# Building a lookup table from transposed rows with float32r products, ahead of a gather-and-gate loop

**Profile.** One profiled execution on the slowest core, in us unless ns is written; L12 is line 12 of the kernel. 1 busy time (PEld: TensorE's weight loads), 2 busy tenths in 40 slices (PEclk: granted clock), 3 DMA queues, 4 the chain that ended last, 5 costly groups with the idle time before them and its releaser, 6 DMA issues.

```text
span 1447.5 us, 28596 instructions
## 1 busy us (share of the span) xinstructions
PE 1403.3 (97%) x8602; PEld 1361.5 (94%) x8602; DVE 1099.2 (76%) x1954; ACT 973.9 (67%) x2054; POOL 867.8 (60%) x863
## 2 busy tenths in 40 slices
PE   7878799999999999999999999999999999999998
PEld 4555699999999999999999999999999999999998
DVE  5656477877777777877778777787777877777777
ACT  0000477777777777777777777777777777777776
POOL 1000677666666666666667666666666666666660
PEclk9999899999999999999999999999999999999999
DMA  8999899999999999999999999999999999999993
GB/s 292 394 404 374 286 360 371 346 329 349 336 336 336 331 338 330 326 344 338 335 324 342 337 336 334 332 342 328 331 344 327 335 333 337 333 337 336 337 337 113
DMA packets 180512, 482.38 MB, mean 333 GB/s; under 512 B 32128, under 2 KB 95168, under 8 KB 180480
## 3 DMA queue, kind: packets, MB, share of 16 engines
q0 software_dynamic: 65680, 322.93, 64.9%
q1 hardware_dynamic: 107312, 119.66, 25.7%
q10 hardware_dynamic: 7488, 39.39, 6.7%
HBM read 389.58 MB, written 92.27 MB: 333 GB/s over the span
## 4 chain that ended last, share of the span: by engine, by line
PE 91%; DMA 5%; SPq 1%; DVE 1%; issue 1%; POOL 0%; ACT 0%; ACTq 0%; POOLq 0%; DVEq 0%
PE gate_ps L318 59%; PE agg_ps L301 29%; DMA rows<-emb 3%; PE gate_ps L273 2%; DMA table<-rows 2%; SPq L181 1%; PE agg_ps L273 1%; SPq L182 1%; DMA bias_ih<-b_ih 1%; DVE rows L423 0%; DMA rows<-table,near_index 0%; PE agg_ps L257 0%; POOL rows L244 0%; DVE diff L483 0%; DVE result L489 0%
## 5 line engine op out<-in xcount | busy, mean ns | idle before, releaser
L244 POOL DMA_INDIRECT rows<-table,near_index x820 | 853.7, 1041 | 385.8 <-issue 218.8
L318 PE MATMUL gate_ps<-w_high,x_high 128*125 128x384 f32 x1640 | 593.6, 362 | 0.0
L318 PE MATMUL gate_ps<-w_high,x_low 128*125 128x384 f32 x1640 | 554.8, 338 | 0.0
L318 PE MATMUL gate_ps<-w_low,x_high 128*125 128x384 f32 x1640 | 551.1, 336 | 0.0
L301 PE MATMUL agg_ps<-adj,rows 125*128 125x150 f32 x3280 | 488.2, 291 | 8.6 <-DMA rows<-table,near_index 8.5
L301 PEld LDWEIGHTS agg_ps<-adj,rows 125*128 125x128 f32 x3280 | 465.3, 190 | 9.9 <-DMA rows<-table,near_index 9.8
L352 ACT ACTIVATE x_high<-agg_ps 128x500 fp32r<-128x500 f32 x410 | 244.2, 596 | 311.5 <-PE agg_ps L301 309.0
L370 ACT ACTIVATE rz<-gate_ps 125x512 f32<-125x512 f32 x410 | 245.0, 598 | 146.6 <-PE gate_ps L318 145.0
L464 DVE TENSOR_TENSOR new<-rz,rows 125x256 f32<-125x256 f32 x410 | 174.5, 426 | 194.8 <-ACT rz L370 182.1
L456 DVE TENSOR_TENSOR x_low<-agg_ps,x_high 128x500 fp32r<-128x500 f32 x410 | 279.0, 680 | 57.1 <-ACT x_high L352 15.7
L318 PEld LDWEIGHTS gate_ps<-w_low,x_high 128*125 128x125 f32 x1640 | 305.1, 186 | 0.0
(11 more groups left out here) (29 smaller groups left out, 159.6 us busy)
## 6 DMA issues: line engine op xcount, KB each, us to landing
out<-result SPq DMA_DIRECT2D x205, 256.0 KB
adj<-adjacency SPq DMA_DIRECT2D x548, 75.0 KB
table<-rows ACTq DMA_DIRECT2D x49, 768.0 KB, 5.8
rows<-table,near_index POOLq DMA_INDIRECT x820, 6.3
adj<-adjacency SPq DMA_DIRECT2D x274, 37.5 KB
emb_cols<-emb_t SPq DMA_DIRECT2D x49, 128.0 KB, 5.0
rows<-emb SPq DMA_DIRECT2D x49, 128.0 KB, 6.1
item<-items POOLq DMA_DIRECT2D x1, 432.0 KB, 7.2
```

The costliest lines, as they stand in the source:

```text
L244: pool.indirect_dma_start(out=rows[:, slot, q, :], out_offset=None, in_=table, in_offset=bass.IndirectOffsetOnAxis(ap=near_index[:, part, ...
L318: last = nc.tensor.matmul(pair[0:HALF, q * BANK:q * BANK + GATES * HIDDEN], x[:, x_slot, 2 * n + q, 0:HALF], w[:, n, :], start=False, stop ...
```

**Timings so far.**

| what | value |
|---|---|
| time, median of 3 runs | 1446.64 us (1444.11 to 1450.01) |
| time of the profiled execution | 1449.35 us |
| its span | 1447.5 us |
| busy TensorE, VectorE, ScalarE, GpSimd | 97%, 76%, 67%, 60% |
| moved by DMA | 482.38 MB, 333 GB/s over the span |
| 50 to 100 us: TensorE busy, DMA share, GB/s | 45.19 of 50 us, 1.04, 398 |
| 200 to 300 us: TensorE busy, DMA share, GB/s | 100.00 of 100 us, 1.03, 361 |
| granted TensorE clock, 130 to 160 us, 200 to 300 us | 0.75, 1.00 |

**Task.**

```python
hidden = emb[items]
n = A.shape[1]
input_in = jnp.matmul(A[:, :, :n], hidden @ w_in.T + b_in) + b_iah
input_out = jnp.matmul(A[:, :, n:], hidden @ w_out.T + b_out) + b_oah
inputs = jnp.concatenate([input_in, input_out], axis=2)
gi = inputs @ w_ih.T + b_ih
gh = hidden @ w_hh.T + b_hh
i_r, i_i, i_n = jnp.split(gi, 3, axis=2)
h_r, h_i, h_n = jnp.split(gh, 3, axis=2)
resetgate = jax.nn.sigmoid(i_r + h_r)
inputgate = jax.nn.sigmoid(i_i + h_i)
newgate = jnp.tanh(i_n + resetgate * h_n)
return newgate + inputgate * (hidden - newgate)
```

**Change tried.**

- The transposed copy of the embedding is no longer an input. Each tile is loaded once, as rows, into a buffer of its own (`emb_rows`, seven slots); TensorE transposes it (two 128x128 transposes) into PSUM.
- ScalarE rounds the transposed tile to float32r (`emb_high`), VectorE subtracts to get `emb_low`; the weights are split likewise. The product is three float32r terms instead of one fp32 product. PSUM for the products has three pairs of banks instead of four.
- ScalarE copies the embedding rows into the output buffer, which a DMA did before.
- The constant is summed behind the first tile.
- The first loads of the adjacency go out behind tile 20, the first copy of indices ahead of the wait for the stores, and the first gates ahead of the third aggregation. The split of the gate weights is moved into the tile loop.

```diff
             def load_emb(t):
                 s, r = t % TABLE_SLOTS, t // TABLE_SLOTS
                 if r > 0:
-                    sp.wait_ge(row_stored[s], 16 * r)
-                sp.dma_start(emb_cols[:, s, :], emb_t[t]).then_inc(emb_loaded[s], 16)
-                sp.dma_start(rows[:, s, :, H_AT:ROW], emb_v[t]).then_inc(emb_loaded[s], 16)
+                    sp.wait_ge(state_copied, t - TABLE_SLOTS + 1)
+                    sp.wait_ge(emb_transposed, t - TABLE_SLOTS + 1)
+                sp.dma_start(emb_rows[:, s, :, :], emb_v[t]).then_inc(emb_loaded[s], 16)
...
-            sp.wait_ge(zeroed, 2)
-            for s in range(0, ADJ_SLOTS * TRIO, TRIO):
-                load_adj(0, s)
+            for t in range(TABLE_TILES):
+                load_emb(t)
+                if t == ADJ_AT:
+                    sp.wait_ge(zeroed, 2)
+                    for s in range(0, ADJ_SLOTS * TRIO, TRIO):
+                        load_adj(0, s)
...
+            def load_index(r, s):
+                pool.tensor_copy(near_index[:, s // ROW_SLOTS, :],
+                                 index[:, bass.ds((r * BODY + s) * 2, 2 * ROW_SLOTS)])\
+                    .then_inc(near_index_ready, 1)
+
             pool.wait_ge(index_ready, 1)
+            load_index(0, 0)
             for s in range(TABLE_SLOTS):
                 pool.wait_ge(row_stored[s], 16 * (TABLE_TILES // TABLE_SLOTS))
...
+            def transpose_emb(t):
+                pe.wait_ge(emb_loaded[t % TABLE_SLOTS], 16 * (t // TABLE_SLOTS + 1))
+                if t >= 2:
+                    pe.wait_ge(emb_split, t - 1)
+                at = (t % 2) * BANK
+                for n in range(2):
+                    last = nc.tensor.transpose(agg_ps[:, at + n * 128:at + (n + 1) * 128],
+                                               emb_rows[:, t % TABLE_SLOTS, n, :], ident[:, :])
+                last.then_inc(emb_transposed, 1)
+
+            def linear(t):
+                pe.wait_ge(emb_split, t + 1)
                 for n in range(2):
                     u = 2 * t + n
-                    if u == 3:
+                    if u == PAIRS - 1:
                         pe.wait_ge(bias_gate_ready, 1)
-                    if u >= 4:
-                        pe.wait_ge(row_ready, u - 3)
+                    if u >= PAIRS:
+                        pe.wait_ge(row_ready, u - PAIRS + 1)
                     for b in range(2):
-                        last = nc.tensor.matmul(table_ps[u % 4][:, b * BANK:b * BANK + PART],
-                                                emb_cols[:, s, n * 128:(n + 1) * 128],
-                                                w_tab_sb[:, b * PART:(b + 1) * PART], start=True, stop=True)
+                        for k, (x, w) in enumerate(((emb_high, w_tab_high), (emb_high, w_tab_low),
+                                                    (emb_low, w_tab_high))):
+                            last = nc.tensor.matmul(table_ps[u % PAIRS][:, b * BANK:b * BANK + PART],
+                                                    x[:, t % 2, n * 128:(n + 1) * 128],
+                                                    w[:, b * PART:(b + 1) * PART], start=(k == 0), stop=(k == 2))
                     last.then_inc(linear_done, 1)
+
+            pe.wait_ge(ident_loaded, 16)
+            transpose_emb(0)
+            transpose_emb(1)
+            pe.wait_ge(w_tab_high_ready, 1)
+            pe.wait_ge(w_tab_low_ready, 1)
+            linear(0)
+            sum_const()
+            for t in range(1, TABLE_TILES):
+                if t + 1 < TABLE_TILES:
+                    transpose_emb(t + 1)
+                linear(t)
...
+                if is_first(r) and s == 0:
+                    gates(r, s)
+                    aggregate(*ahead)
+                    return
...
+            def store_rows(t):
                 s = t % TABLE_SLOTS
                 act.wait_ge(row_ready, 2 * (t + 1))
+                act.wait_ge(state_copied, t + 1)
                 act.dma_start(table_v[t], rows[:, s, :, :]).then_inc(row_stored[s], 16)
+
+            for t in range(TABLE_TILES):
+                s, at = t % TABLE_SLOTS, (t % 2) * BANK
+                act.wait_ge(emb_transposed, t + 1)
+                if t >= 2:
+                    act.wait_ge(linear_done, 2 * (t - 1))
+                nc.scalar.activation(emb_high[:, t % 2, :], agg_ps[:, at:at + TABLE_TILE], ACT.Copy)\
+                    .then_inc(emb_high_ready, 1)
+                if t >= TABLE_SLOTS:
+                    act.wait_ge(row_stored[s], 16 * (t // TABLE_SLOTS))
+                nc.scalar.activation(rows[:, s, :, H_AT:ROW], emb_rows[:, s, :, :], ACT.Copy)\
+                    .then_inc(state_copied, 1)
+                if t >= 2:
+                    store_rows(t - 2)
...
+            store_rows(TABLE_TILES - 2)
+            store_rows(TABLE_TILES - 1)
...
+            def split_emb(t):
+                at = (t % 2) * BANK
+                dve.wait_ge(emb_high_ready, t + 1)
+                nc.vector.tensor_tensor(emb_low[:, t % 2, :], agg_ps[:, at:at + TABLE_TILE],
+                                        emb_high[:, t % 2, :].bitcast(f32), ALU.subtract).then_inc(emb_split, 1)
...
                 rows_of(t)
+                if t + 2 < TABLE_TILES:
+                    split_emb(t + 2)
```

More of the change, by code:

```diff
@@ L34 @@
 COPIES = TABLE_ROWS - VOCAB
+ADJ_AT = 20
 BANK = 512
@@ L67, in exists, with build @@
     return not isinstance(r, int) or r * BODY + s < GROUPS
-def build(nc, adjacency, items, emb, emb_t, w_tab, w_ih, b_tab, b_ih, b_agg, out):
+def build(nc, adjacency, items, emb, identity, w_tab, w_ih, b_tab, b_ih, b_agg, out):
     f32, f32r, i32 = mybir.dt.float32, mybir.dt.float32r, mybir.dt.int32
@@ L86, in build @@
         w_tab_sb = sbuf("w_tab_sb", [HIDDEN, LINEAR])
+        w_tab_high = sbuf("w_tab_high", [HIDDEN, LINEAR], f32r)
+        w_tab_low = sbuf("w_tab_low", [HIDDEN, LINEAR], f32r)
         bias_tab = sbuf("bias_tab", [128, LINEAR])
@@ L103, in build @@
         near_index = sbuf("near_index", [128, BODY // ROW_SLOTS, 2 * ROW_SLOTS], i32)
-        emb_cols = sbuf("emb_cols", [HIDDEN, TABLE_SLOTS, TABLE_TILE])
+        ident = sbuf("ident", [128, 128])
+        emb_rows = sbuf("emb_rows", [128, TABLE_SLOTS, 2, HIDDEN])
+        emb_high = sbuf("emb_high", [HIDDEN, 2, TABLE_TILE], f32r)
+        emb_low = sbuf("emb_low", [HIDDEN, 2, TABLE_TILE], f32r)
         rows = sbuf("rows", [128, ROW_SLOTS, 2, ROW])
@@ L117, in build @@
         gate_ps = [psum(f"gate_ps{n}") for n in range(PAIRS)]
-        table_ps = [*gate_ps, agg_ps]
+        table_ps = gate_ps
         tab_weights_loaded = sem("tab_weights_loaded")
         gate_weights_loaded = sem("gate_weights_loaded")
+        agg_bias_loaded = sem("agg_bias_loaded")
         biases_loaded = sem("biases_loaded")
@@ L133, in build @@
         emb_loaded = [sem(f"emb_loaded{s}") for s in range(TABLE_SLOTS)]
+        ident_loaded = sem("ident_loaded")
+        emb_transposed = sem("emb_transposed")
+        w_tab_high_ready = sem("w_tab_high_ready")
+        w_tab_low_ready = sem("w_tab_low_ready")
+        emb_high_ready = sem("emb_high_ready")
+        emb_split = sem("emb_split")
+        state_copied = sem("state_copied")
         linear_done = sem("linear_done")
@@ L173, in _ @@
         def _(sp):
-            sp.dma_start(bias_agg[:, :], b_agg).then_inc(biases_loaded, 16)
-            sp.dma_start(w_all[:, :, :], w_ih.rearrange("n k c -> k n c")).then_inc(gate_weights_loaded, 16)
+            sp.dma_start(ident[:, :], identity).then_inc(ident_loaded, 16)
+            sp.dma_start(bias_agg[:, :], b_agg).then_inc(agg_bias_loaded, 16)
             def load_emb(t):
@@ L179, in load_emb @@
                 if r > 0:
-                    sp.wait_ge(row_stored[s], 16 * r)
-                sp.dma_start(emb_cols[:, s, :], emb_t[t]).then_inc(emb_loaded[s], 16)
-                sp.dma_start(rows[:, s, :, H_AT:ROW], emb_v[t]).then_inc(emb_loaded[s], 16)
-            for t in range(TABLE_TILES):
-                load_emb(t)
+                    sp.wait_ge(state_copied, t - TABLE_SLOTS + 1)
+                    sp.wait_ge(emb_transposed, t - TABLE_SLOTS + 1)
+                sp.dma_start(emb_rows[:, s, :, :], emb_v[t]).then_inc(emb_loaded[s], 16)
             def load_adj(r, s):
@@ L235, in step @@
                 if s % ROW_SLOTS == 0:
-                    pool.tensor_copy(near_index[:, part, :],
-                                     index[:, bass.ds((r * BODY + s) * 2, 2 * ROW_SLOTS)])\
-                        .then_inc(near_index_ready, 1)
+                    if not (is_first(r) and s == 0):
+                        load_index(r, s)
                     pool.wait_ge(near_index_ready, r * (BODY // ROW_SLOTS) + part + 1)
@@ L252, in _, with sum_const @@
         def _(pe):
[L254 to L265, removed]
+            def sum_const():
+                pe.wait_ge(gate_weights_loaded, 16)
+                pe.wait_ge(spread_ready, 2)
+                for n in range(2):
```

(40 more changed lines are left out.)

**Forecast.** The table stage, the first 150 us, was taken as bound by DMA; at 2.45 us a tile it gets 14 us shorter, adjacency cost and earlier starts about cancelling: 1446.6 - 14 = 1432.6 us, predicted 1433 us, range 1424 to 1443.

**Outcome.** Faster: a run takes 0.86% less time than it did.

| | before | after |
|---|---|---|
| median of 6 runs each, us | 1446.46 (1444.11 to 1450.01) | 1435.22 (1433.95 to 1435.45) |
| ratio, 95% interval | | 0.9914 [0.9897, 0.9930] |
| profiled execution: own time, span | 1449.35, 1447.5 | 1435.43, 1433.5 |
| last table store lands, us of the span | 149.9 | 135.8 |

The kernel is faster by 11.2 us, 0.86%.

What follows compares the result with a forecast made beforehand.

Steps and rivals of the forecast that it cites:

- DMA price: Table stage: DMA takes 2.73 us a tile before, 2.24 us after, with 0.35 us for the one load left; 24 us less.
- TensorE price: Table stage: twelve float32r matmuls at 1.75 to 2.08 us and two transposes at about 0.45 us, 2.2 to 2.5 us a tile.
- earlier first tile: Start of the table stage: the first tile comes earlier; with the earlier copy of indices this returns 1 to 2 us.
- earlier copy of indices: Copy of indices issued earlier; together with the earlier first tile it returns 1 to 2 us.
- The adjacency's 2 us: Middle of the table stage: the loads of the adjacency cost about 2 us of the 14 us gained.
- 12 us from the last store's landing to the first aggregation: Behind the table stage: the 12 us between last store's landing and first aggregation stay as they were.
- tile's price: Table stage: 2.45 us a tile with DMA and the other engines close together, 120 us in all, 14 us less.
- crowded engines: Table stage: TensorE, VectorE and ScalarE come close to DMA's 2.24 us, so a tile is taken at 2.45 us.

**Why the prediction was right.**

**What it said.** The table stage is bound by DMA at 2.73 us a tile; leaving out the second load makes that 2.24 us; TensorE, VectorE and ScalarE come close, so a tile takes 2.45 us and the stage gets 14 us shorter, 13 to 14 us in the whole: 1433 us, 1424 to 1443. Measured: 1435.2 us, 11.2 us less (ratio 0.9914 [0.9897, 0.9930]).

**The main cause of the gain is the second embedding load that is gone.** With the load alone put back the kernel took 1457.2 us instead of 1435.2. With the two placements of the change undone as well, so that the cost stands by itself, it is 1444.85 us with the second load and 1429.33 us without: 15.5 us, and the last table store landed 15.6 us later (145.1 against 129.5 us). The two DMA queues of that pair from 30 to 100 us (q10 the stores, q1 the loads; packets, MB, share of 16 engines), first with the second load, then without:

```profile
q10 hardware_dynamic: 3835, 20.91, 72.4%
q1 hardware_dynamic: 10790, 6.80, 30.6%
```

```profile
q10 hardware_dynamic: 4559, 24.88, 85.5%
q1 hardware_dynamic: 4499, 4.11, 16.9%
```

DMA is full in both, and a tile goes through it in 2.63 us with the load and in 2.21 us without. In the kernel before, the two queues took 0.733 and 0.305 of the 70 us from 30 to 100 us:

```profile
q10 hardware_dynamic: 3873, 21.15, 73.3%
q1 hardware_dynamic: 10558, 6.69, 30.5%
```

21.15 MB of stores are 26.9 tiles, 2.60 us a tile, with loads at 0.84 us. With one load, and the adjacency loads behind the last tile's, it was 2.22 us and 0.38 us. 0.38 us less x 49 tiles is 18.6 us, 20.6 us by the pair above; 15.5 came through. Not every microsecond of the second load had a price: from 10 to 20 us, where DMA has room, its share was 0.81 with the load and 0.53 without.

**The ledger**, from medians: -1.5 us for transposes, float32r products and an early first row at the old traffic (ratio to before 0.9985 [0.9975, 0.9995]); -15.5 us for the load; +5.9 us for the two placements; together -11.1 us, measured -11.2. The first term can't be split further: the first row came 1.7 us earlier in that kernel, which is as much as the term. The kernels were timed in three sessions, where the kernel before took 1446.5, 1446.8 and 1446.4 us, so the terms are good to about a microsecond. The intervals against before of the runs with one placement undone overlap that of the changed kernel. That each placement costs something rests on the medians, on the single times (the slowest with one undone was 1432.15 us, the fastest of the changed kernel 1433.95 us) and on the landing of the last store, which moved by about as much.

**The DMA price was right.** 2.24 us a tile was forecast, 2.22 us measured; 0.35 us for the load, 0.38 us measured (adjacency loads behind the last tile's, 30 to 100 us).

**The TensorE price was too high, which hid a second fact.** Forecast 2.2 to 2.5 us a tile, measured 1.99 us: twelve float32r matmuls of 320 columns took 1.77 us, which the forecast had at 1.75 to 2.08, and two transposes 0.22 us and not 0.45. The chain of waits, in the middle of the stage:

```profile
96.08 0.22 PE agg_ps L286 x2
96.30 1.77 PE gate_ps L301 x12
```

The chain follows TensorE like this from 65.9 to 124.8 us, so by itself it would name TensorE as the limit; it isn't. A faster TensorE was worth little, since the excess of stores only queued up: the last one took 9.22 us to land, against 3.76 us before. With the fp32 product put back on the transposed tile, TensorE's tile is 2.37 us, 0.38 us longer, and the last product was some 9 us later, but the last store took 3.18 us and landed 2.4 us later, and the kernel took 1439.2 us, 4.0 us more. An engine that ends earlier than DMA can carry off moves its lead into the queue.

**The placements cost more than was forecast.** The forecast gave about 2 us to the adjacency loads and took 1 to 2 us back for an earlier first tile and an earlier copy of indices: 0 to 1 us in all, where undoing both takes 5.9 us off. The adjacency's 2 us was low by 0.6 to 2.3 us, and the earlier first tile had the wrong sign. Behind tile 20 the 18 small transfers kept the queue of SyncE for 21 us, while a tile was used up every 1.99 us; the seven slots ran dry and DMA went down to 0.92 of the stretch from 60 to 80 us. With them behind the last load the kernel took 1430.9 us, 4.3 us less; with the constant's sum moved already, they cost 2.6 us (1431.97 against 1429.33 us). And the first tile isn't earlier but later: the first row needs the bias, the bias needs the constant's sum, and that now runs behind the first product. VectorE wrote its first row at 17.7 us; before it was this:

```profile
15.04 0.82 DVE L423 TENSOR_TENSOR rows<-gate_ps,bias_tab 128x640 f32<-128x640 f32 x1 [1.19 <-PE gate_ps L273]
```

With the sum put between the first two transposes, in a wait of TensorE, the first row came at 13.15 us and the kernel took 1432.0 us, 3.2 us less; with the adjacency moved already, 1.6 us less. The index copy ahead of the wait and the first gates ahead of the third aggregation brought nothing that can be seen: from the last landing to the first aggregation it is 7.0 us after 7.1 us, and from the first aggregation to the second group's gates 9.6 us (142.76 to 152.35) after 9.3 us (157.08 to 166.38). They weren't tried alone. The forecast's 12 us from the last store's landing to the first aggregation were read at the third one, at 161.99 us; the first began at 157.08 us. The forecast held that nothing changes there, and that was right.

**The tile's price came out right in part by luck.** From the first row to the last landing the kernel before took 134.9 us (15.04 to 149.9), 2.75 us a tile, and the changed one 118.1 us (17.7 to 135.8), 2.41 us; 2.45 was forecast. The forecast got there by adding 0.2 us a tile, 10 us in all, to 2.24 us of DMA for three engines in each other's way. The steady stretch shows no such cost: TensorE needs 1.99 us a tile, VectorE keeps up with it, and DMA is full at 2.22 us. The 49 tiles at 2.22 us are 108.8 us. Of the 9.3 us above that, 3.1 go away when the adjacency loads are moved (115.0 us, from 16.31 to 131.3). 6.2 us stay: some 2.8 us are the bytes of the adjacency itself, an estimate from 12 transfers of 75 KB and 6 of 37.5 KB at the 415 GB/s of the stage, and the rest lies at the start and the end, where DMA isn't full (0.98 from 20 to 30 us, 0.80 from 120 to 130 us). These took what the forecast had set aside for crowded engines. The stage is 16.8 us shorter counted so, and the first row that comes 2.6 us later makes 14.2 us of it.

**What to carry to other kernels.**

In a stage bound by DMA, count a tile's packets and bytes: a value that is in SBUF already is cheaper copied by an idle engine (0.41 us of ScalarE here) than loaded again, even where TensorE has to transpose it. Then look for what leaves DMA empty, the chain to the first store and anything else in the queue that feeds it: most of such a hole is lost (a first row 4.5 us earlier brought the last landing 3.4 us forward), while time gained on an engine that is not the limit mostly comes back as a longer wait of the last store (products that ended 9 us later moved it by 2.4 us). The chain of waits alone doesn't tell the two apart. Put one-time transfers behind the last load of the stage, where no other load stands behind them.

**What the runs showed of the hardware.**

- Issuing took longer while stores were being made. The 18 adjacency transfers took 21 us to issue in the middle of the stage, 1.3 us each up to 60.6 us and about 0.55 us each behind that, when TensorE had had no tile since 57.1 us, and 10.8 us behind the last load. The chain of the changed kernel, SyncE's queue, at the turn:

```profile
59.28 1.28 SPq L203
60.61 0.59 SPq L203
61.24 0.58 SPq L203
```

- A transpose of fp32 through TensorE cost half of what the same columns cost in an fp32 matmul: 0.11 us for 128 columns, where two matmuls of 320 columns (four records) took 1.09 us in the kernel before, 0.54 us each and 0.22 us for 128 columns, both at a granted clock of 1.00. TensorE: Matmul & The Clock Gate of the Trainium skill, in the glossary of its terms (xbus), says of the transpose mode that it is four times as fast for FP32; here it is twice, against the fp32 matmul. Whether these transposes ran in that mode the trace doesn't say.
- DMA held 415 GB/s for 70 us with stores to HBM and loads from it together (adjacency moved behind the last load). DMA: Bandwidth & Descriptors of the Trainium skill, "Where 436 GB/s comes from", gives 435 GB/s for the ports of SBUF, says that between HBM and SBUF the limit of about 358 GB/s for a core binds, and names 425 GB/s as measured for 16 MB. This trace, of one core, is above the limit of 358 and near the other two:

```profile
30.00:100.00 70.00, 69.90 (x485) 68.30 (x484) 66.99 (x106) 25.34 (x70) 0.00 (x0) 1.00 1.03 415
```

- Runs of 512 bytes cost more than their bytes: with the second load put back and the placements undone, both loads took 0.306 x 70 us for 26 tiles, 0.82 us a tile. Less 0.38 us for the load in runs of 1 KB, the same 131 KB in runs of 512 B cost 0.45 us, an estimate by that difference.
- After 14.9 us without work TensorE came back at the lower of its two levels, 1.2 GHz: eight records of an aggregation took 2.37 us (142.76 us) at a granted clock of 0.50, and 1.02 us once it was 1.00, 2.4 GHz. That wait is as long as the stores and gathers take, and a faster table product makes it longer: 8.5 us before, 8.7 us with the fp32 product put back, 14.9 us after, 19.1 us with the adjacency moved. After the 8.7 us eight records took 2.37 us as well, again at 0.50. No run kept TensorE busy through it, so what the clock costs at this place is open.
